# Attention scores from two fp16 parts, two heads at a time on separate row halves of TensorE, in place of three bf16 parts and one head

## The edit

- q and k are split into two fp16 parts in place of three bf16 parts; a score is three products of parts (48 rows) in place of six (96 rows). The rotation tables are multiplied by a power of two found at run time from the weights, and the exponential takes its scale from a register.
- Two heads lie in the two halves of the partitions (rows 0 to 47 and 64 to 111). A first-pass unit is one tile of queries against 512 keys for two heads, where it was one head against 1024 keys; the minima of the two key halves are joined by a small DVE operation for each group of 16 units. In the second pass even heads use the lower rows and odd heads the upper, with two rows for the maximum.
- The first pass runs 12 steps ahead in place of 20. The list schedule goes; a step is score 0, unit, score 1, score 2, unit, score 3, value products.
- The maxima are turned by a DVE transpose and no more on PE, once for each half of a quad, and reach their rows by way of DRAM.
- SP's order is new: the denominators go in one transfer in place of four, straight after a sum is saved; the spreading of reciprocals is a step of its own, one transfer in place of four, behind the maxima. A quad's q and k come in twelve transfers in place of nine.
- The second half's normalisation stands at step 10 in place of 7.

```diff
-MT_AT = 1
+TURN_AT = 0
 RECIP_AT = 4
-NORM_AT = (2, 7)
-LEAD = 20
+NORM_AT = (2, 10)
+LEAD = 12
 VW = 32
-NPROD = 6
-QPART = [0, 0, 0, 1, 1, 2]
-KPART = [0, 1, 2, 0, 1, 0]
+NPARTS = 2
+QPART = (0, 0, 1)
+KPART = (0, 1, 0)
+NPROD = len(QPART)
 SROWS = NPROD * HD
-MROWS = 3
-SCALE = 1.0 / HD
+MROWS = 2
+UNITS = 2 * STEPS
+GROUP = UNITS // QB
+MCOLS = QUAD * (ST // QB)
+MUP = 2.0 ** 15
+SMALLEST, LARGEST = 2.0 ** -49, 2.0 ** 76
+EXPONENT = 0x7F800000
...
+def unit(b):
+    return (b // (GROUP // 2)) % 2, (ST // QB) * (b // GROUP) + (b % (GROUP // 2)) // 2, b % 2
+def turned_at(g):
+    return [g // (STEPS // QB) - 1] if g % (STEPS // QB) == TURN_AT and g >= STEPS // QB else []
...
 def ring_entries(j, first, last):
...
     g = j + LEAD
     if not (last and g // STEPS > 1):
         out += [("S1", g // STEPS, 2 * (g % STEPS)), ("S1", g // STEPS, 2 * (g % STEPS) + 1)]
-    if g % STEPS == MT_AT and not (last and g // STEPS - 1 > 1):
-        out.append(("MT", g // STEPS - 1, 0))
+    out += [("MT", m, 0) for m in turned_at(g) if not (last and m >= 2 * QB)]
...
+UNIT_AT = (0, 2)
...
 def ring_schedule(first, last):
...
+    out = [[] for _ in range(GAPS * ITSTEPS)]
+    for j in range(ITSTEPS):
+        units = 0
+        for entry in ring_entries(j, first, last):
+            if entry[0] == "S1":
+                units += 1
+            out[GAPS * j + UNIT_AT[max(units, 1) - 1]].append(entry)
     return out
...
-    parts = nc.dram_tensor("qk_parts", [3, 3, P, TOK], BF16).ap()
+    parts = nc.dram_tensor("qk_parts", [NPARTS, 3, P, TOK], F16).ap()
+    mrows = [nc.dram_tensor(f"max_rows{n}", [MROWS * MCOLS, P], F16).ap() for n in range(2)]
...
+        q1 = [w2h[p][:, :, :].rearrange("p c d -> p (c d)").bitcast(F16)[:, 0:2 * S]
+              .rearrange("p (j t) -> p j t", j=2) for p in range(2)]
+        k1 = [sb(f"k1_{p}", [P, S], F16) for p in range(2)]
+        q2 = [sb(f"q2_{p}", [P, 2, S], F16) for p in range(2)]
+        k2 = [sb(f"k2_{p}", [P, S], F16) for p in range(2)]
         v2 = [sb(f"v2_{p}", [P, ST, VW]) for p in range(2)]
-        negmax = [sb(f"negmax{p}", [P, QUAD, ST]) for p in range(2)]
-        mrest = [sb(f"mrest{n}", [P, 2, ST]) for n in range(2)]
-        mparts = [sb(f"mparts{p}", [P, MROWS, QUAD, ST], BF16) for p in range(2)]
-        mturned = [sb(f"mturned{p}", [MROWS * QUAD * ST, P], BF16) for p in range(2)]
+        negmax = [sb(f"negmax{n}", [P, 2, 2, 2, ST // QB]) for n in range(2)]
+        mleast = [sb(f"mleast{n}", [P, MCOLS]) for n in range(2)]
+        mscaled = [sb(f"mscaled{n}", [P, MCOLS]) for n in range(2)]
+        mparts = [sb(f"mparts{n}", [P, MROWS, MCOLS], F16) for n in range(2)]
+        mturned = [sb(f"mturned{n}", [P, MROWS * MCOLS], F16) for n in range(2)]
...
             def load_quad(dst_q, dst_k, i, p, done):
                 g, b = i // B, i % B
-                for r in range(NPROD):
-                    src = parts[QPART[r], ds(g, 1), P // 2 * p:P // 2 * (p + 1), ds(b * S, S)]
-                    sp.dma_start(dst_q[p][r * HD:(r + 1) * HD, :, :],
-                                 src.rearrange("a (h d) t -> d (a h) t", d=HD)).then_inc(done[p], 16)
-                for r0, r1 in ((0, 3), (3, 5), (5, 6)):
-                    src = parts[KPART[r0]:KPART[r1 - 1] + 1, NG, ds(g * HD, HD), ds(b * S, S)]
-                    sp.dma_start(dst_k[p][r0 * HD:r1 * HD, :], src).then_inc(done[p], 16)
+                rows = [[slice(P // 2 * e + r * HD, P // 2 * e + (r + 1) * HD) for e in range(2)] for r in range(NPROD)]
+                heads = [parts[c, ds(g, 1), P // 2 * p:P // 2 * (p + 1), ds(b * S, S)]
+                         .rearrange("a (j e d) t -> e d (a j) t", j=2, e=2) for c in range(NPARTS)]
+                keys = [parts[c, NG, ds(g * HD, HD), ds(b * S, S)] for c in range(NPARTS)]
+                for r, c in enumerate(QPART):
+                    for e in range(2):
+                        sp.dma_start(dst_q[p][rows[r][e], :, :], heads[c][e]).then_inc(done[p], 16)
+                for r, c in enumerate(KPART):
+                    for e in range(2):
+                        sp.dma_start(dst_k[p][rows[r][e], :], keys[c]).then_inc(done[p], 16)
...
+            def place_maxima(i, m):
+                p, half = (m // QB) % 2, m % QB
+                sp.wait_ge(m_turned, 4 * i + m + 1)
+                at = slice(half * (S // QB), (half + 1) * (S // QB))
+                sp.dma_start(mrows[half].rearrange("r (b n) -> b r n", b=4), mturned[half][:, :]).then_inc(mrows_out[half], 16)
+                sp.wait_ge(mrows_out[half], 16 * (2 * i + m // QB + 1))
+                for e in range(2):
+                    row = P // 2 * e + SROWS
+                    sp.dma_start(q2[p][row:row + MROWS, :, at],
+                                 mrows[half].rearrange("(c e j t) n -> e c j (t n)", c=MROWS, e=2, j=2)[e]).then_inc(mrows_in[half], 16)
 
             def move_sums(i, k):
 
                 quad, half = k // QB, k % QB
                 sp.wait_ge(osum_done, 4 * i + k + 1)
+                sp.dma_start(dens[:, :], osum[HD:P:VW, :].rearrange("h (g n) -> h g n", g=HD)).then_inc(dens_in, 16)
                 for h in range(QUAD):
-                    sp.dma_start(dens[HD * h:HD * (h + 1), :],
-                                 osum[VW * h + HD:VW * h + HD + 1, :].rearrange("a (g n) -> a g n", g=HD)
-                                 ).then_inc(dens_in, 16)
-                for h in range(QUAD):
-                    to = (quad * QUAD + h) * HD
-                    sp.dma_start(attnt[to:to + HD, half, :], osum[VW * h:VW * h + HD, :]).then_inc(moved[half], 16)
+                    at = (quad * QUAD + h) * HD
+                    sp.dma_start(attnt[at:at + HD, half, :], osum[VW * h:VW * h + HD, :]).then_inc(sums_in[half], 16)
+            def spread_recips(i, k):
+                quad, half = k // QB, k % QB
                 sp.wait_ge(recip_done, 4 * i + k + 1)
                 sp.dma_start(recip_rows.rearrange("h (g n) -> (h g) n", g=HD), dens[:, :]).then_inc(recip_out, 16)
                 sp.wait_ge(recip_out, 16 * (4 * i + k + 1))
-                for h in range(QUAD):
-                    to = (quad * QUAD + h) * HD
-                    sp.dma_start(recips[to:to + HD, half, :],
-                                 recip_rows[h].partition_broadcast(HD)).then_inc(moved[half], 16)
-            def refill(i):
-                sp.wait_ge(m_split, 4 * i + 2)
-                load_pass1(i + 1, 0)
-                move_sums(i, 0)
-                place_maxima(i, 1)
-                sp.wait_ge(m_split, 4 * i + 4)
-                load_pass1(i + 1, 1)
-                sp.wait_ge(s2_done, 4 * STEPS * (2 * i + 1))
-                load_pass2(i + 1, 0)
-                move_sums(i, 1)
-                move_sums(i, 2)
-                place_maxima(i + 1, 0)
-                sp.wait_ge(s2_done, 4 * STEPS * (2 * i + 2))
-                load_pass2(i + 1, 1)
-                move_sums(i, 3)
+                at = quad * QUAD * HD
+                sp.dma_start(recips[at:at + QUAD * HD, half, :],
+                             recip_rows.unsqueeze(1).broadcast_to([QUAD, HD, 512])).then_inc(recips_in[half], 16)
 
             def store_out(b, ready):
                 sp.wait_ge(ring_free, ready)
                 sp.dma_start(out_v[ds(b, 1)].rearrange("a p t d -> p (a t) d"),
                              y[:, ds(b * ST, ST), :]).then_inc(out_done, 16)
 
+            def refill(i, first, last, stored):
+                if not first:
+                    move_sums(i - 1, 3)
+                    sp.wait_ge(s2_done, 4 * STEPS * (2 * i))
+                load_pass2(i, 1)
+                place_maxima(i, 1)
+                if not first:
+                    spread_recips(i - 1, 3)
+                if not last:
+                    sp.wait_ge(m_split, 4 * i + 2)
+                    load_pass1(i + 1, 0)
+                move_sums(i, 0)
+                place_maxima(i, 2)
+                spread_recips(i, 0)
+                if stored:
+                    store_out(i - (NIT - 3), ring_place(i, ("WO", 1, 0), False, last))
+                move_sums(i, 1)
+                if not last:
+                    sp.wait_ge(s2_done, 4 * STEPS * (2 * i + 1))
+                    load_pass2(i + 1, 0)
+                place_maxima(i, 3)
+                spread_recips(i, 1)
+                if not last:
+                    sp.wait_ge(m_split, 4 * i + 4)
+                    load_pass1(i + 1, 1)
+                move_sums(i, 2)
+                if not last:
+                    place_maxima(i, 4)
+                spread_recips(i, 2)
...
+            def split_max(i, m):
+                n = m % 2
+                g = 4 * i + m
+                pool.wait_ge(m_least, g + 1)
+                nc.gpsimd.tensor_tensor(mscaled[n][:, :], mleast[n][:, :], mdown[:, :].broadcast_to([P, MCOLS]), ALU.mult).then_inc(m_scaled, 1)
+                pool.wait_ge(m_scaled, g + 1)
+                if not (isinstance(g, int) and g < 2):
```

(171 more changed lines are left out.)

91 lines of the change are left out of this document (31 added, 60 removed).

## What the kernel has to compute

```python
def attention(x):                      # x: (4, 1024, 256), normalised
    q = (x @ wq + bq).reshape(b, s, 16, 16)
    k = (x @ wk + bk).reshape(b, s, 2, 16)
    v = (x @ wv + bv).reshape(b, s, 2, 16)
    q = (q * cos + rotate_half(q) * sin) * hd ** (-0.5)
    k = k * cos + rotate_half(k) * sin
    scores = jnp.einsum('bqhd,bkhd->bhqk', q, k_exp) * hd ** (-0.5)   # k_exp: each key group for 8 heads
    attn = jax.nn.softmax(scores, axis=-1)
    return jnp.einsum('bhqk,bkhd->bqhd', attn, v_exp).reshape(b, s, d) @ wo + bo

def ffn(x):
    return fwht(silu(x @ W1.T) * (x @ W3.T)) @ W2.T

xn = layernorm(x)
out = x + attention(xn) + ffn(xn)
```

## Baseline

| | |
|---|---|
| time, median of 3 runs | 1273.32 us (1269.59 to 1274.9) |
| profiled execution: span | 1273.1 us |
| PE busy | 1154.2 us (91%), 6144 matmuls |
| DVE busy | 882.7 us (69%) |
| ACT busy | 678.3 us (53%) |
| POOL busy | 159.5 us (13%) |
| PE busy from 560 to 1200 us | 609.75 of 640 us, granted clock 0.97 |
| DVE, ACT busy from 560 to 1200 us | 489.76 us, 444.37 us |
| DMA share from 560 to 1200 us | 0.29 |

### Profiler output for the unedited kernel

The page is one execution under the profiler, slowest core; times in us unless marked ns, Lnnn a source line. Parts: engine busy times, 40 slices in busy tenths (PEclk is TensorE's granted clock), DMA queues, the critical chain, the costliest instruction groups (busy, mean ns, idle before and its releaser), DMA issues.

```text
span 1273.1 us, 19955 instructions
## 1 busy us (share of the span) xinstructions
PE 1154.2 (91%) x6144; PEld 539.3 (42%) x6144; DVE 882.7 (69%) x1097; ACT 678.3 (53%) x1245; POOL 159.5 (13%) x251
## 2 busy tenths in 40 slices
PE   4798898899897899999999899899999989989984
PEld 3588788778882132232223223223223323323211
DVE  5856755775556987787868678678777867867500
ACT  2312321332230077767757667676776766767782
POOL 5503312330320000000000000000000001000000
PEclk9899999999896599999989899899999989989997
DMA  6011101101127105033024222422403403422211
GB/s 167 12 44 54 54 0 54 54 14 40 37 57 105 26 11 76 22 62 77 15 58 60 34 46 45 71 38 48 72 14 72 70 15 75 77 38 46 69 26 46
DMA packets 60684, 63.54 MB, mean 50 GB/s; under 512 B 20688, under 2 KB 40144, under 8 KB 60624
## 3 DMA queue, kind: packets, MB, share of 16 engines
q1 hardware_dynamic: 55760, 61.06, 23.7%
q10 hardware_dynamic: 4864, 1.84, 0.7%
HBM read 44.11 MB, written 13.89 MB: 46 GB/s over the span
## 4 chain that ended last, share of the span: by engine, by line
PE 71%; DVE 10%; DMA 7%; issue 5%; SPq 4%; ACT 2%; ACTq 1%; POOL 0%; POOLq 0%; DVEq 0%
PE ps L911 20%; PE ps L1051 17%; PE ps L1038 16%; PE ps L1006 15%; DMA dens<-osum 5%; DVE negmax L860 4%; PE ps L1016 2%; DVE xn L708 2%; ACT work L681 2%; SPq L392 1%; SPq L423 1%; SPq L396 1%; DMA k<-qk_parts 1%; PE ps L922 1%; PE ps L963 1%
## 5 line engine op out<-in xcount | busy, mean ns | idle before, releaser
L681 ACT ACTIVATE work<-ps 128x512 f32<-128x512 f32 x1024 | 561.9, 599 | 299.1 <-PE ps L1038 284.5
L860 DVE TENSOR_REDUCE negmax<-ps 128x1 f32<-128x1024 f32 x512 | 603.5, 1218 | 129.4 <-PE ps L1006 126.1
L1006 PE MATMUL ps<-k,w2h 96*128 96x512 bf16 x1024 | 333.6, 410 | 35.3 <-DVE negmax L860 26.9
L1051 PE MATMUL ps<-work,v 128*32 128x512 f32 x2048 | 279.1, 618 | 0.2
L911 PE MATMUL ps<-xnt_p,w_p 128*128 128x512 f32 x768 | 190.9, 402 | 5.6 <-DVE work L758 5.6
L1038 PE MATMUL ps<-q,k 99*128 99x512 bf16 x512 | 178.1, 395 | 6.3 <-ACT work L681 6.3
L1038 PE MATMUL ps<-qkp,k 99*128 99x512 bf16 x512 | 172.2, 386 | 10.0 <-ACT work L681 10.0
L1006 PEld LDWEIGHTS ps<-k,w2h 96*128 96x128 bf16 x1024 | 93.1, 101 | 197.2 <-DVE negmax L860 94.3
L911 PEld LDWEIGHTS ps<-xnt_p,w_p 128*128 128x128 f32 x768 | 142.8, 190 | 38.7 <-DVE work L758 5.9
L633 ACT ACTIVATE work<-ps 128x512 f32<-128x512 f32 x64 | 38.4, 599 | 216.4 <-PE ps L911 143.1
L1038 PEld LDWEIGHTS ps<-q,k 99*128 99x128 bf16 x512 | 48.8, 99 | 174.9 <-ACT work L681 122.4
(11 more groups left out here) (63 smaller groups left out, 584.5 us busy)
## 6 DMA issues: line engine op xcount, KB each, us to landing
w2h<-qk_parts SPq DMA_DIRECT2D x96, 128.0 KB
qk_parts<-qkp SPq DMA_DIRECT2D x24, 384.0 KB, 3.2
qkp<-qk_parts SPq DMA_DIRECT2D x48, 128.0 KB
q<-qk_parts SPq DMA_DIRECT2D x48, 128.0 KB
x_in<-in_x SPq DMA_DIRECT2D x8, 512.0 KB, 4.1
x_in<-osum SPq DMA_DIRECT2D x128, 32.0 KB, 2.0
xn<-recip_rows SPq DMA_DIRECT2D x128, 32.0 KB, 1.8
k<-qk_parts SPq DMA_DIRECT2D x32, 96.0 KB
```

The lines of the kernel that those rows point to most:

```text
L681: nc.scalar.activation(prob[j % 2][:, h, :], ps[:, 4 + u % 3, :], ACT.Exp, scale=SCALE).then_inc(exp_done, 1)
L860: nc.vector.tensor_reduce(negmax[a % 2][:, h, t:t + 1], two, AX.XY, ALU.max, negate=True).then_inc(ring_free, 1)
L1006: m = pe.matmul(two[:, e, :], q1[p][:, h, t * P:(t + 1) * P], k1[p][:, e * 512:(e + 1) * 512], start=True, stop=True)
L1051: m = pe.matmul(ps[VW * h:VW * (h + 1), 7, :], v2[p][:, kt, :], prob[s % 2][:, h, :], start=(kt == 0), stop=(kt == ST - 1))
```

## Measured

Change in run time: -12.5%.

| | before | after |
|---|---|---|
| time, median | 1273.52 us | 1113.81 us (1113.7 to 1114.09) |
| ratio | | 0.8745, interval 0.8727 to 0.8764 |
| span of the profiled execution | 1273.1 us | 1112.3 us |

A forecast was written before the change was run, and what follows sets the result against it. The prediction took PE to bound a step where the change acts. The second stage falls from 845 to 717 us and scaling adds some 4: 1273 - 128 + 4, about 1150 us, range 1105 to 1215.

The forecast's parts named there:

- a step of 2.84 us without a gap: Where the change acts, PE bounds a step: eight matmuls at 0.21 us each and 1.00 us for the value products.
- a unit's two matmuls would overlap: A unit's pair lies on different row halves; if it overlaps, a step loses 2 x 0.21 us on PE.
- four value products in 1.00 us: Value products of a step: four in 1.00 us were taken to show that matmuls on separate array parts overlap.
- The step that failed: At the start of the kernel, scaling was said to add some 4 us.
- The stall at the reciprocal: DVE held by the denominators' transfers, 60.1 us in 27 waits: most of a step's missing 0.33 us, some of it returning.
- 2.7 us on average: A full step after the change, put at 2.7 us for 244 steps, against 3.17 us for 236 before.
- its undisturbed step: A step with both unit pairs overlapped: 2.42 us on PE, meeting DVE at 2.36 and ACT at 2.40.
- the maxima and SP's order: In the steps, the longer way of the maxima and SP's order may cost part of the gain; no separate size given.
- The sum: Second stage from 845 us to 717 us, scaling some 4 us more: 1273 - 128 + 4, about 1150 us.
- The way to slower: With PE no longer full its clock falls; a step takes twice 2.0 us, about 1450 us; slower given 0.06.

## Review

### Why the prediction was right on the time, and where its sum was off

**The main cause is that matmuls on separate row halves of TensorE run at the same time.** The prediction said that PE bounds a step of 2.84 us without a gap and that a unit's two matmuls would overlap. That held: steps take 2.48 us in the loop after the change. With every matmul put back on all rows and nothing else of the change undone, they took 2.84 us, and the stretch of steps grew from 688.7 to 758.9 us: 70.2 of the 160.8 us between the two profiled executions. The rest is about 40 us by the order of small transfers, 22.7 us by a shorter lead and 22.4 us in the first stage, as told below. The Trainium skill, "TensorE: Matmul & The Clock Gate", Part 3, says that matmuls in distinct row groups run concurrently; the trace agrees, with five matmuls in 0.83 us that would take 1.23 one by one.

Two readings behind the prediction's step were weaker than its outcome. Its terms, eight matmuls at 0.21 us and 1.00 us for the value products, make 2.68 us and not 2.84: starts are nearer 0.22 us apart, and the value products start 0.32 us behind the last score. And it took four value products in 1.00 us as a sign that matmuls on separate parts of the array overlap; that is 0.25 us each, which by itself shows no overlap beside 0.21. The trace counts eight records there, 0.125 us each, where f32 matmuls of 512 columns in the first stage start 0.24 us apart (36 in 8.66 us).

**The step that failed: the first stage was put down as 4 us slower, and it became 22.4 us faster.** Only the added scaling at the start was counted. That cost is about 2.5 us: PE turns the second block's input at 69.3 us, before at 66.9. The gain was left out. Before, POOL split the q and k remainders and then added the output bias, both late in a block, and DVE's four normalisations beside it took 4.58 us. Timelines of one block, before and then after:

```profile
193.52 4.58 DVE L708 TENSOR_SCALAR xn<-x_in,mv,rstd 128x256 f32<-128x256 f32 x4
...
195.24 2.38 POOL L507 TENSOR_TENSOR y<-x_in,bo_sb 128x1024 f32 x1
...
198.24 1.96 PE L922 MATMUL ps<-ident,xn 128*128 128x128 f32 x8 [3.23 <-DVE xn L708]
```

```profile
193.18 1.38 DVE L711 TENSOR_SCALAR xn<-x_in,mv,rstd 128x256 f32<-128x256 f32 x4
...
194.69 1.09 PE L958 MATMUL ps<-ident,xn 128*128 128x128 f32 x8 [0.96 <-DVE xn L711]
```

PE waited 3.23 us for them, and behind that wait it ran at a granted clock of 0.50, its level of 1.2 GHz: the windows of the block before that one give the clock (the third column from the end) during the wait, for the transposes, and later:

```profile
150.40:153.70 3.30, 0.14 (x1) 0.00 (x0) 3.30 (x4) 0.00 (x0) 2.78 (x2) 0.92 0.55 182
153.70:156.00 2.30, 2.20 (x11) 2.21 (x12) 2.22 (x4) 1.41 (x3) 0.00 (x0) 0.50 1.02 300
...
160.00:167.00 7.00, 7.00 (x61) 7.00 (x61) 0.84 (x2) 0.00 (x0) 0.00 (x0) 1.00 0.00 0
```

That made the eight transposes 1.96 us long in place of 1.09, in five of the six blocks that show this wait; behind the first such wait, of 3.24 us, they took 1.09 at a clock of 1.00. With only POOL's addition moved ahead of the split in the kernel before, the time fell by 20.2 us, from 1275.58 to 1255.36, and the first reduction came 17.2 us earlier. So where POOL's work lay is worth about 17 of the 22.4 us. The change moved that work by removing the split from POOL, as its trace shows; no run did that alone. The Trainium skill, "GPSIMD Engine Reference", 1. Specifications, says that GpSimd shares its SBUF interfaces with VectorE, and that VectorE instructions with two SBUF inputs or in a 2-port mode contend with it. The trace agrees in that the four take 4.58 us beside POOL and 1.38 without; which of the two cases they are, no run shows.

A second part lies at the end of the stage. Before, PE's first unit waited 6.36 us for a load of k, and it waited as long with POOL's addition moved. After the change it waited 0.56 us: a quad's q and k are 576 KB in place of 960, and SP issues the first of them 1.4 us ahead of PE's last products of the first stage (358.4 and 359.8 us) and no longer 1.7 us behind (377.0 and 375.3). No run took these two apart.

**The stall at the reciprocal was real, but it was misread.** The prediction took that line's 60.1 us of idle time as 27 waits of about 2 us, and as most of the 0.33 us that an average step lost. The idle time lies in few waits, ten in the whole trace: seven of 3.8 to 5.0 us, one in each iteration but the last, and three of 15.7, 17.3 and 4.0 us at the very end, behind DVE's last reduction (1198.4 us). In the chain of waits stand, at each of the seven, the denominators: 2 KB transfers that land 6.6 to 9.9 us after their issue, where 1.7 us is usual, behind a load of the next iteration. With that one load issued later in the kernel before, the seven waits are gone, the three at the end stay (37.0 us), and the time fell by 40.4 us, to 1235.14. The change issues the denominators ahead of that load. With the overlap taken away again, its steps take 758.9 us in all, 44.8 less than before (803.7); the kernel before with the load later has 763.5. So this order can account for about 40 of the 44.8 us, though no run put the old order into the kernel after.

**The step was predicted at 2.7 us on average, and it is 2.70** (688.7 us over 255 intervals). That the two agree so closely is luck in part: the prediction set 0.28 us above its undisturbed step by judgement, for what would be left of the stall at the reciprocal and for the maxima and SP's order. The trace has the extras elsewhere: 5.3 to 5.5 us in each of the two steps of an iteration with an output projection, which the prediction did not name, and about 3 us lost where one iteration follows another. The undisturbed step had been put at 2.42 us, from the units' pairs alone; it is 2.48 in the loop and 2.39 in the first and last iterations, and scores 1 and 2 overlap as well. What holds it now can be read from the timeline as a circle, which is an argument and not shown: score 0 starts at 804.01, its exponential at 804.52, the last score, which needs that bank, at 805.17, the value products at 805.49, and score 0 again at 806.49. DVE's two reductions, 2.36 us, are hardly shorter. No run took the circle apart, and why the loop's steps are 0.08 us longer than the unrolled ones is open.

**The sum.** The part from the first reduction to the end was forecast to shrink by 128 us and shrank by 138.4. Both sides of that difference were put too low, at 845 and 717 us for 878.8 and 740.4, and the errors cancel in part. Of the 138.4 us, 22.7 us are the lead, where 16 units fewer run alone, and these ride on eight more steps at nearly no cost. With the first stage off by 26, the time is 36 us under the 1150 us forecast, inside its range of 1105 to 1215. The way to slower, a clock that falls as PE gains slack, did not come: from 790 to 831 us the granted clock is 1.00. Its price, twice 2.0 us a step, also does not follow from the 2.42 us that the prediction gave a step.

### What to carry to other kernels

Where PE is the bound and the contraction fits in half the rows, putting neighbours on separate halves is worth their overlap, up to the next engine's time: here 0.36 us of a 2.84 us step, with ACT and DVE at 2.4. Read a line's idle time with its number of waits and their places, not over its count: one long wait in each iteration pointed at an order of transfers that could be turned round, which was worth 40 us without touching the arithmetic, while the longest waits of all, at the end, cost nothing that this order could give back. And ask what a removed operation leaves room for on the engine that shared its time; 17 of the 22 us of the first stage came from the place of POOL work that the prediction never priced.

### What the runs showed of the hardware that was not expected

- Changing between matmuls on half the rows and on all rows costs about 0.10 us each time: with the first-pass units on all rows and the scores on halves a step took 3.03 us, against 2.84 with all of them on all rows, and the whole kernel 1238.09 us against 1193.37 (some 8 us of that difference are four steps at a granted clock of 0.50). The Trainium skill, "TensorEngine Tiling (Array Packing)", Key Properties, says that changing the tiling mode drains TensorE; the trace agrees, with 0.32 us between starts where 0.21 is usual. A half-way change to row halves can therefore be worse than none.
- A DVE instruction can last about as long as POOL's one beside it: after the change one that takes 0.68 us took 2.77 us beside the 2.43 us addition. It is not so for every pair: in the kernel before, where the same operation ran beside POOL's split, none took over 0.79 us. The lines of the long one:

```profile
186.26 2.43 POOL L526 TENSOR_TENSOR y<-x_in,bo_sb 128x1024 f32 x1
186.46 2.77 DVE L790 TENSOR_TENSOR hid_p<-work,hid_p 128x512 fp32r<-128x512 f32 x1
```
